# Second attention reordered and its FFN regrouped in a ViT tower kernel on one core

**Trace summary.** The page is one execution under the profiler, slowest core; times in us unless marked ns, Lnnn a source line. Parts: engine busy times, 40 slices in busy tenths (PEclk is TensorE's granted clock), DMA queues, the critical chain, the costliest instruction groups (busy, mean ns, idle before and its releaser), DMA issues.

```text
span 503.7 us, 9625 instructions
## 1 busy us (share of the span) xinstructions
PE 459.9 (91%) x3906; PEld 371.0 (74%) x3906; DVE 337.2 (67%) x768; ACT 178.6 (35%) x326; POOL 179.5 (36%) x194
## 2 busy tenths in 40 slices
PE   3999899999999999999999797898897779999995
PEld 1779899999456778777877686568797637777774
DVE  3996696674435775899997576091698485777423
ACT  3712312111444200577777166541231132333320
POOL 0023303221930000899897235215300461344301
PEclk9999999999999999999999998899999659999999
DMA  8970300000400187334345623360000300100001
GB/s 338 429 297 1 74 1 1 1 2 0 142 0 1 32 255 216 64 80 87 67 85 95 181 65 124 95 118 21 1 1 1 116 22 0 49 23 24 16 18 39
DMA packets 56054, 40.11 MB, mean 80 GB/s; under 512 B 30362, under 2 KB 53802, under 8 KB 55402
## 3 DMA queue, kind: packets, MB, share of 16 engines
q1 hardware_dynamic: 52698, 34.67, 24.6%
q10 hardware_dynamic: 3056, 4.33, 2.4%
q0 software_dynamic: 256, 0.49, 0.4%
HBM read 26.41 MB, written 13.07 MB: 78 GB/s over the span
## 4 chain that ended last, share of the span: by engine, by line
PE 75%; DVE 15%; issue 3%; DMA 3%; POOL 2%; ACT 2%; POOLq 0%; SPq 0%; DVEq 0%
PE bank L511 13%; PE bank L894 10%; PE bank L904 7%; PE bank L598 6%; PE bank L667 5%; PE bank L630 5%; PE bank L497 4%; PE bank L767 3%; PE bank L690 2%; PE bank L620 2%; PE bank L678 2%; PE bank L738 2%; PE bank L849 2%; PE bank L718 2%; PE bank L826 2%
## 5 line engine op out<-in xcount | busy, mean ns | idle before, releaser
L511 PE MATMUL bank<-arena_qk,arena_x 128*128 128x193 f32 x528 | 91.4, 332 | 2.3 <-DVE arena_x L962 1.6
L511 PEld LDWEIGHTS bank<-arena_qk,arena_x 128*128 128x128 f32 x528 | 88.1, 193 | 4.3 <-issue 3.9
L1557 POOL TENSOR_TENSOR arena_nn<-arena_nn,st 100x432 f32<-100x432 f32 x32 | 33.1, 1035 | 65.8 <-DVE st L1135 65.2
L894 PE MATMUL bank<-arena_ht,arena_qk 96*128 96x384 f32 x144 | 50.1, 506 | 1.3 <-ACT arena_ht L1465 1.3
L894 PEld LDWEIGHTS bank<-arena_ht,arena_qk 96*128 96x128 f32 x144 | 28.3, 199 | 20.6 <-issue 2.4
L1513 ACT ACTIVATE arena_x<-bank,bf1s 128x384 f32<-128x384 f32 x36 | 20.9, 580 | 55.5 <-PE bank L894 55.5
L904 PE MATMUL bank<-arena_qk,arena_x 128*128 128x192 f32 x216 | 37.1, 329 | 0.8 <-ACT arena_x L1513 0.7
L1452 ACT ACTIVATE arena_nn<-arena_nn 100x432 f32<-100x432 f32 x32 | 19.0, 594 | 52.6 <-POOL arena_nn L1557 52.6
L904 PEld LDWEIGHTS bank<-arena_qk,arena_x 128*128 128x128 f32 x216 | 35.0, 189 | 2.9 <-ACT arena_x L1513 2.6
L1563 POOL TENSOR_TENSOR arena_nn<-arena_nn,rs 100x432 f32<-100x432 f32 x32 | 34.5, 1080 | 1.2 <-DVE rs L1119 1.0
L667 PE MATMUL bank<-arena_qk 32*36 32x72 f32 x768 | 34.0, 403 | 0.8 <-DVE arena_x L1088 0.8
(11 more groups left out here) (192 smaller groups left out, 894.3 us busy)
## 6 DMA issues: line engine op xcount, KB each, us to landing
arena_x<-in_x SPq DMA_DIRECT2D x3, 1536.0 KB, 19.4
c_scratch<-arena_x SPq DMA_DIRECT2D x18, 216.0 KB, 3.7
arena_nn<-c_scratch SPq DMA_DIRECT2D x32, 121.5 KB
arena_x<-in_x ACTq DMA_DIRECT2D x3, 768.0 KB, 7.5
arena_ht<-in_wtok SPq DMA_DIRECT2D x4, 576.0 KB, 11.1
arena_x<-in_x SPq DMA_DIRECT2D x1, 2304.0 KB, 28.9
chosen_scratch<-arena_nn SPq DMA_DIRECT2D x2, 864.0 KB, 5.8
v_scratch<-arena_x ACTq DMA_DIRECT2D x6, 288.0 KB, 3.6
```

Source lines behind the costliest of these rows:

```text
L511: mm = pe.matmul(bank[:, b, c0:c0 + D + 1], xs[:, slot(r), c, u, :], vw[:, a, u, c, :], start=(first and c == 0), stop=(last and c == CH - 1))
L894: mm = pe.matmul(bank[:, 4 + u % 2, 0:CHUNK], wf[:, kk, W1 + k * P:W1 + (k + 1) * P], nt_[:, kk, i * CHUNK:(i + 1) * CHUNK], start=(kk == ...
L1557: pool.tensor_tensor(sv, sv, mx[0:100, n % NR, :].unsqueeze(2).to_broadcast([100, H, T]), ALU.subtract).then_inc(s_sub, 1)
```

**Timings so far.**

| | before |
|---|---|
| time, median of 3 (lowest to highest) | 507.97 us (504.83 to 509.53) |
| profiled execution: its time, its span | 505.5 us, 503.7 us |
| granted TensorE clock, mean | 0.971 |

**Computes.**

```python
# _L0_ffn_ref, hidden_states [64, 36, 192], H = 12, F = 768
normed = _ln(hidden_states, g1, b1)
scores = sigmoid(einsum('bld,d->bl', normed, Wr) + br)
k = max(1, int(round(0.15 * l)))                    # 5 tokens of each image
_, idx = top_k(-scores, k)
attn_mask = zeros((b, l), bool).at[arange(b)[:, None], idx].set(True)
q, kk, v = (normed @ W + bias for Wq, Wk, Wv), split into heads
probs = softmax(einsum('blhd,bmhd->bhlm', q, kk) / sqrt(dh))
attn_out = einsum('bhlm,bmhd->blhd', probs, v).reshape(b, l, d) @ Wo + bo
w = scores / (sum(scores, axis=1) + 1e-06)
pooled = einsum('bl,bld->bd', w, normed)
mix_out = (normed + scores[..., None] * pooled[:, None, :]) @ Wm + bm
h = hidden_states + where(attn_mask[..., None], attn_out, mix_out)
n2 = _ln(h, g2, b2)
out = _layernorm(hidden_states + h + gelu(n2 @ W1 + bf1) @ W2 + bf2)
```

**Patch.** Packed image rows: the two images of a pair take 36 + 36 rows of the probabilities and values instead of 64 + 36, and the zeroing on GpSimd is replaced by two smaller memsets on VectorE. The router product and its exponential come after the first key product. The nine mix products ahead of the pooled sums move behind them; the mix products now stand in five groups (4, 5, 3, 4, 2). Half of the pooled sums moves behind the transposes of the chosen rows. The masked queries are made straight from PSUM, six pieces on VectorE and six on ScalarE. The value bias goes through Wo once into the output bias. The chosen rows of the first three tiles come from one-hot products; the other tiles still come by way of memory. The clock-keeping products ahead of the second attention's transposes go. In the FFN, the 192 contraction rows become 128 and 64; the last 64 are held twice, on partitions 0 to 63 for one half of the columns and 64 to 127 for the other, and the six units of a block go in two groups of three, with FFN2 tiles of the block before in between. The diff, cut to its core:

```diff
-NMIX, NMIX2 = 9, 14
+MIXA, MIXB, MIXC, MIXD = 4, 9, 12, 16
...
+        n2a = aht[:, 0:TOK]
+        n2b = aht[:, TOK:2 * TOK]
+        n2s = aqk[:, 2 * TOK:2 * TOK + 4 * TPR * P].rearrange("p (s n o) -> p s n o", s=2, n=TPR)
...
-        W2X = 64 + T
+        W2X = 2 * T
...
+        QE_DVE = [(0, k) for k in range(6)]
+        QE_ACT = [(1, k) for k in range(6)]
...
             sp.wait_ge(sc_out, 48)
-            for i in range(4):
+            for i in range(1, GRID):
                 load_chosen(i)
             for n in range(NT):
-                if n in (0, TPR):
-                    load_chosen(4 + n // TPR)
...
-                if i == 1:
-                    pe.wait_ge(zz_ready, 1)
-                    pe.matmul(bank[:, 6, 0:T], ident2, zz[:, :, :].rearrange("p e n -> p (e n)"),
-                              start=True, stop=True).then_inc(z_ps, 1)
...
+                    if u == 0:
+                        pe.wait_ge(zz_ready, 1)
+                        pe.matmul(bank[:, 6, 0:T], ident2, zz[:, :, :].rearrange("p e n -> p (e n)"),
+                                  start=True, stop=True).then_inc(z_ps, 1)
...
-            for n in range(NMIX):
-                mix(n)
+            def pooled(m):
+                for n in range(NT):
+                    mm = pe.matmul(bank[0:HALF, 2, m * B:(m + 1) * B], norm[:, n, m * HALF:(m + 1) * HALF], pwd[:, n, :],
+                                   start=(n == 0), stop=(n == NT - 1))
+                return mm
...
             pe.wait_ge(oh_ready, 2)
             for m in range(2):
-                pe.matmul(bank[0:HALF, 4 + m, SLOT * B:(SLOT + 1) * B], brow_bc("b1")[:, m * HALF:(m + 1) * HALF], wdiag,
+                pe.matmul(bank[0:HALF, 2, (2 + m) * B:(3 + m) * B], brow_bc("b1")[:, m * HALF:(m + 1) * HALF], wdiag,
                           start=True, stop=True)
-            for m in range(2):
-                for n in range(NT):
-                    mm = pe.matmul(bank[0:HALF, 4 + m, NSEL * B:SLOT * B], norm[:, n, m * HALF:(m + 1) * HALF], pwd[:, n, :],
-                                   start=(n == 0), stop=(n == NT - 1))
+            pooled(0)
             pe.wait_ge(g_in, 48)
...
+            pooled(1).then_inc(pool_ps, 1)
             pe.wait_ge(z_exp, 1)
             pe.wait_ge(g_ready, 2)
...
-            pe.wait_ge(x2_ready, NMIX)
             pe.wait_ge(pg_ready, 1)
             for kk in range(2):
-                mm = pe.matmul(bank[:, 3, 0:D], gt[:, kk, NSEL:NSEL + 2, :].rearrange("p s b -> p (s b)"),
-                               wf[:, kk, WM:WM + D], start=(kk == 0), stop=(kk == 1))
+                pe.matmul(bank[:, 3, 0:D], gt[:, kk, NSEL:NSEL + 2, :].rearrange("p s b -> p (s b)"),
+                          wf[:, kk, WM:WM + D], start=(kk == 0), stop=(kk == 1))
+            for kk in range(2):
+                mm = pe.matmul(bank[:, 3, D:2 * D], bvb[:, kk, :], wf[:, kk, WO:WO + D], start=(kk == 0), stop=(kk == 1))
             mm.then_inc(pm_ps, 1)
-            for n in range(NMIX, NMIX2):
+            for n in range(MIXA):
                 mix(n)
-            pe.wait_ge(qe_ready, 7)
+            pe.wait_ge(qe_ready, 13)
...
+            for n in range(MIXA, MIXB):
+                mix(n)
             def turn2(k):
...
-                keep_clock(14 if k == 0 else 1, 4 + k % 2)
+                    pe.wait_ge(x2_ready, MIXB)
...
-            pe.wait_ge(ctx_ready, 2)
+            for n in range(MIXB, MIXC):
+                mix(n)
+            pe.wait_ge(c2_ready, PAIRS // 2)
             pe.wait_ge(pm_ready, 1)
             for k in range(3):
                 rows = P if k < 2 else B
                 for m in range(2):
-                    mm = pe.matmul(bank[0:rows, 3 + k, 0:D], o2t[:, m, :, :].rearrange("p s b -> p (s b)")[:, k * P:k * P + rows],
+                    mm = pe.matmul(bank[0:rows, (3, 6, 7)[k], 0:D], o2t[:, m, :, :].rearrange("p s b -> p (s b)")[:, k * P:k * P + rows],
                                    wf[:, m, WO:WO + D], start=(m == 0), stop=(m == 1))
                 mm.then_inc(as_ps, 1)
-            pe.wait_ge(as_ready, 3)
-            for n in range(NMIX2, NT):
+            pe.wait_ge(ohx_ready, 3)
+            for k in range(3):
+                rows = P if k < 2 else B
+                pe.wait_ge(as_ready, k + 1)
+                for n in range(TPR):
+                    mm = pe.matmul(bank[:, n, 0:D], ohx[0:rows, k, 2 * n:2 * n + 2, :].rearrange("p t b -> p (t b)"),
+                                   asel[0:rows, k, :], start=(k == 0), stop=(k == 2))
+                    if k == 2:
+                        mm.then_inc(sel_ps, 1)
+            for n in range(MIXC, MIXD):
                 mix(n)
             def n2_turn(i):
                 if i:
-                    pe.wait_ge(n2t_ready, 2 * i)
-                for n in range(TPR * i, TPR * i + TPR):
-                    pe.wait_ge(n2_ready, n + 1)
+                    pe.wait_ge(f1_ready, 6 * i - 2)
+                pe.wait_ge(n2_ready, (TPR + 1) * (i + 1))
+                for j in range(TPR):
                     for m in range(2):
-                        mm = pe.transpose(bank[0:HALF, 2 + m, n % TPR * P:n % TPR * P + P],
-                                          mrg[:, 2 + i % 2, n % TPR, m * HALF:(m + 1) * HALF], ident)
+                        mm = pe.transpose(bank[:, m, j * P:(j + 1) * P], n2s[:, i % 2, j, m * P:(m + 1) * P], ident)
                 mm.then_inc(n2_ps, 1)
-            def ffn1(i):
+            def ffn1(i, part):
                 pe.wait_ge(n2t_ready, 2 * (i + 1))
-                for k in range(FF // P):
-                    u = 6 * i + k
-                    if u >= 2:
-                        pe.wait_ge(f1_ready, u - 1)
-                    for kk in range(2):
-                        mm = pe.matmul(bank[:, 4 + u % 2, 0:CHUNK], wf[:, kk, W1 + k * P:W1 + (k + 1) * P],
-                                       nt_[:, kk, i * CHUNK:(i + 1) * CHUNK], start=(kk == 0), stop=(kk == 1))
+                units = range(3 * part, 3 * part + 3)
+                for k in units:
+                    if i or part:
+                        pe.wait_ge(f1_ready, 6 * i + k - 2)
+                    for h in range(2):
+                        pe.matmul(bank[:, 2 * (k % 3) + h, 0:HC], w1s[:, 0, k * P:(k + 1) * P],
+                                  n2a[:, i * CHUNK:(i + 1) * CHUNK].rearrange("p (j h b) -> p h j b", h=2, b=B)[:, h],
+                                  start=True, stop=False)
+                for k in units:
+                    for h in range(2):
+                        mm = pe.matmul(bank[:, 2 * (k % 3) + h, 0:HC], w1s[64 * h:64 * h + 64, 1, k * P:(k + 1) * P],
+                                       n2b[64 * h:64 * h + 64, i * CHUNK:(i + 1) * CHUNK].rearrange("p (j e b) -> p e j b", e=2, b=B)[:, h],
+                                       start=False, stop=True)
                     mm.then_inc(f1_ps, 1)
             def ffn2(n):
...
-            for i in range(1, GRID + 2):
-                if 1 <= i <= GRID:
-                    n2_turn(i - 1)
-                if i >= 2:
-                    for n in range(TPR * (i - 2), TPR * (i - 1)):
-                        ffn2(n)
-                if 1 <= i <= GRID:
-                    ffn1(i - 1)
+            n2_turn(0)
+            for n in range(MIXD, NT):
+                mix(n)
+            for i in range(GRID + 1):
+                if i < GRID:
+                    ffn1(i, 0)
+                if i:
+                    ffn2(TPR * (i - 1))
+                if i < GRID:
+                    ffn1(i, 1)
+                if i:
+                    ffn2(TPR * (i - 1) + 1)
+                if i + 1 < GRID:
+                    n2_turn(i + 1)
+                if i:
+                    ffn2(TPR * (i - 1) + 2)
...
+            for k in range(3):
+                step(dve.tensor_scalar(eqs[:, k, :], rowc[:, 0:2 * TPR], idxf[:, k:k + 1], None, ALU.is_equal))
+            settle()
+            for k in range(3):
+                dve.tensor_tensor(ohx[:, k, :, :], ident2[:, 0:B].unsqueeze(1).to_broadcast([P, 2 * TPR, B]),
+                                  eqs[:, k, :].unsqueeze(2).to_broadcast([P, 2 * TPR, B]), ALU.mult).then_inc(ohx_ready, 1)
...
-            dve.wait_ge(q2_sb, 2)
-            for k in range(6):
-                dve.tensor_scalar(qe[:, :, :, NSEL * k:NSEL * k + NSEL].rearrange("p m b s -> p m s b"), qs[:, :, :, :],
-                                  hmask[:, k:k + 1], None, ALU.mult).then_inc(qe_ready, 1)
+            for m, k in QE_DVE:
+                dve.wait_ge(q2_ps, m + 1)
+                dve.tensor_scalar(qe[:, m, :, NSEL * k:NSEL * k + NSEL].rearrange("p b s -> p s b"),
+                                  bank[0:HALF, 6 + m, 0:NSEL * B].rearrange("p (s b) -> p s b", b=B),
+                                  fcol("bq2", m), hmask[:, k:k + 1], ALU.add, ALU.mult).then_inc(qe_ready, 1)
             dve.wait_ge(pm_ps, 1)
+            bo2 = brow_bc("bo2")
```

(155 more changed lines are left out.)

69 lines of the change are left out of this document (26 added, 43 removed).

**Predicted.** From the key product on, mostly TensorE was taken to bind, with short stretches on VectorE and transfers. Gains of 2.7, 1.7, 5, 0.7, 1, 2 and 9 us, about 22 from 508, gave 486 us, range 478 to 495.

**Outcome.** Change in run time: -3.0%.

| | before | after |
|---|---|---|
| time, median | 508.2 us (504.83 to 509.53, 4 runs) | 492.28 us (491.59 to 493.79, 4 runs) |
| ratio, 95% interval | | 0.9701 [0.9648, 0.9753] |
| profiled execution: its time, its span | 505.5 us, 503.7 us | 493.79 us, 492.0 us |

The kernel is 3% faster, 15.9 us by the medians. The two profiled executions lie only 11.7 us apart in their spans. Part of that is the granted clock of the key products: the 24 of them took 16.2 us in the profiled execution before and 20.7 us in the one after, where the clock was 0.51 for their first 10 us.

The account below looks back on a forecast made before the run.

Parts of the forecast that it names:

- The FFN, forecast at 9 us: FFN blocks: half-height products on disjoint row halves overlap, so a block takes 6.2 us, 1.5 less, 9 us over six.
- The strongest case against it: FFN: half-height passes run one after another, 8.2 us a block; with a low clock, near 514 us; slower by over 1%: 0.03.
- The mix products and the router, forecast at 2.7 us: Ahead of the pooled sums: nine mix products (5.96 us) move into later gaps, the router's result then binds; 2.7 us gained.
- Masked queries, forecast at 1.7 us: Query product to scores: half-size pieces on two engines take about 3 us, 4.2 us with four mix products; 1.7 us gained.
- Value bias, clock-keeping products and the clock, forecast at 3.7 us (0.7, 1 and 2): No separate value bias 0.7 us; fewer clock-keeping products about 1 us; mix products filling idle time where the clock fell 2 us.
- Chosen rows, forecast at 5 us: Ahead of the FFN: one-hot products, about 1 us, replace transfers of 2.83 and 2.86 us; with merges prepared ahead, 5 us.

Follow-up runs that it names:

- three later runs of the new order: The kernel after with one change each: FFN1's half-height products on one row half (0.9947), GpSimd's memset put back (0.9763), chosen rows by memory again (0.9772).

**Why the time came out as it did.**

**The main cause.** The kernel went from 508.2 to 492.3 us (ratio 0.970) mostly by two things, each shown by undoing it. One is the FFN's first product with its 64 leftover contraction rows held twice, so that products for two column halves run on two row halves of the array at once: twelve half-height instructions take 1.18 us, and with both halves put on the same rows 2.14 us, and the kernel 504.9 us (ratio 0.995). The other is where the mix products stand. Nine of them left the chain ahead of the pooled sums and fill gaps behind the query product and the scores; put back ahead, with the gaps left empty, the kernel took 507.4 us (ratio 1.002), with the old clock-keeping products in the gap behind the scores 495.5 us (0.979). These prices don't add up to the gain, as each undoing makes something slower than it was before the change: FFN1 takes 8.2 us a block then (7.74 before), and the gap has no filler at all. Smaller, and seen in its stretch only: without a memset on GpSimd the key products began 3.3 us earlier. The earlier router product, the split pooled sums, the packed image rows, the value bias and the FFN's order were not undone one by one; what they are worth each is not shown.

**The FFN, forecast at 9 us.** Right in its mechanism and its size. The forecast took the overlap of row halves from column halves that ran at twice the rate in the trace before, 6.2 us a block. It came to 6.26 us (1.95 + 1.18, twice) for 7.74: 1.48 us, 8.9 over six blocks. From the first FFN1 product to the last FFN2 product 8.5 us fell away. That this is so near 9 is in part chance: the stretch also gained 1.5 us of clock (the first block's FFN1 took 10.56 us before where the next took 7.74, and 7.55 us after where the next took 6.26), and lost 1.3 us in which TensorE waits for ScalarE's two copies ahead of the second block, and some 0.5 us in FFN2 (6.28 us a block instead of 6.2). VectorE, for which the forecast had 12 us of work a block, has 9.2 us beside TensorE's 13.2, so it does not set the pace there. The strongest case against it, that the half-height passes run one after another, did not happen; the run that put both halves on the same rows shows that it would have eaten most of the gain (ratio 0.995). The Trainium skill, TensorE: Matmul & The Clock Gate, section The mechanism, has matmuls on different row groups of the array overlap; by that statement the forecast step holds, and the trace agrees (0.098 us an instruction, against 0.178 on one row half).

**The mix products and the router, forecast at 2.7 us.** The query product ended 6.1 us earlier. The forecast had the router's result come to bind, a little earlier than before, once the nine mix products had left. In the profiled execution after it did not bind: the indices were ready at 330.4 us instead of 336.9, and TensorE came to the pooled sums only at 337.9, with no wait, since the first 10 us of the key products ran at half clock. In three later runs of the new order, whose key products took 16.0 to 16.4 us, the transfer of the chosen rows did end last, by 0.1 to 0.8 us. So that step holds where the clock is full, and the term that was mis-sized is how much earlier the router comes. For it there are two reasons. Counted from the first key product, the indices were ready after 16.4 us before and after 12.0 to 12.5 us in those three runs, with the router's product and its exponential placed behind the first key product. And a GpSimd memset had held up what comes ahead. Before, at 305.7 us, ahead of the stretch that the forecast looked at, a memset of 32 x 6144 elements ran beside three VectorE normalisations, which took 5.92 us instead of 0.96, and the key products began at 320.5 us; after, without it, at 317.1. With that one memset put back the 5.92 us came back exactly. The Trainium skill, SBUF — State Buffer, section Who interferes with whom, names `tensor_scalar` among the VectorE operations that can contend with GpSimd for a shared port pair, where the later one blocks until the first is done; the trace agrees that one blocks for the other, 5.21 us of memset within 5.92 us, but in the records the VectorE instruction that blocked starts 0.02 us ahead of the memset.

**Masked queries, forecast at 1.7 us.** Nothing came: 6.0 us from query product to scores before, 6.1 after. The step that failed is that the pieces would take 3 us on two engines, and the scores follow 4.2 us behind the query product. A piece of half the size was not half the time: six pieces took 4.19 us on ScalarE and 4.04 on VectorE, 0.7 us each, where the full-size piece had taken 0.89 us. Two mix products (1.57 us) then still stood ahead of the scores, held by ScalarE, which copies their banks only after its six pieces.

**Value bias, clock-keeping products and the clock, forecast at 3.7 us (0.7, 1 and 2).** The sum came near, 3.1 us from the scores to the end of the chosen rows' output product, but not item by item. 2.2 of them are that product itself, 2.19 us at full clock for 4.41. Another 2.2 us are the step from the last context to it (2.0 us instead of 4.2), where VectorE no longer adds the value bias (0.7 us). The 1 us for fewer clock-keeping products did not come: from the first score to the end of the contexts it took 27.5 us instead of 26.3, with VectorE's work on the contexts in the chain of waits. That mix products would fill the idle time in which the clock falls was right; how much hangs on it the forecast did not see. The gap behind the scores needs some filler: without any, TensorE idled 3.2 us there, ran at half its clock for about 30 us, and the kernel lost 11 to 12 us. The mix products replace the 14 clock-keeping ones and do useful work at it.

**Chosen rows, forecast at 5 us.** Lost at this place: from the end of the output product to the first FFN1 product 14.8 us, 13.9 before. The one-hot products themselves work; with the rows read back from memory the stretch from the output product's start to the first FFN1 product took 2.9 us more, and the kernel 494.1 us (ratio 0.977). The step that failed is that the merge and the FFN would follow at once. GpSimd had four additions to mix products ahead of the power step that the merge needs, and the variance waited 1.9 us. With the power step first that stretch was 3.6 us shorter; more than the wait, since behind the shorter idle time the transposes took 0.87 us instead of 1.54 and the two mix products 1.72 instead of 2.56, at a higher clock. The kernel then took 489.6 us, but its ratio, 0.967, is not clear of 0.970. The rest of the forecast 5 us went three ways: the merge starts 2.8 us behind the output product where it was 6.4, since the one-hot products take 3.3 us and not about 1; a copy of 0.7 us stands ahead of the transposes; and two mix products stand ahead of the FFN, 2.6 us at half clock, where TensorE had waited 1.2 us for ScalarE.

**The tail, not in the forecast at all.** It costs 5.1 us, from TensorE's last product to the end 10.2 instead of 5.2. The last block's normalisation now stands behind the output normalisation of the block before, so VectorE adds the last FFN2 product 1.5 us after it is done (483.28 and 481.76) instead of 0.3. And six tiles' stores, not three, are left for the end; each moves at 46 to 47 GB/s, 96 KB in 2.1 us, so the store queue ends 6.5 us after VectorE, 2.6 before. With those stores in halves, on two queues, the gap was 2.55 us, and the DMA share reached 0.77. The Trainium skill, DMA: Bandwidth & Descriptors, section Why a DMA increments its semaphore by 16 and not by 1, says that the number of DMA engines for a transfer is the largest up to 16 that divides the slowest dimension of both its sides; these stores have two positions outermost. The trace agrees: a DMA share of 0.14 is 2.2 of 16 engines while they run.

**The whole.** The forecast was 486 us in a range of 478 to 495; the time lies 6 us over the 486 and within the range, although the chosen rows and the masked queries brought nothing and the tail cost 5.1 us, because the mix products' term came out at more than twice its size. By stretches of the profiled pair (spans 503.7 and 492.0 us), what was forecast and missing (5 + 0.9 for the chosen rows, 1.8 for the masked queries, 5.1 for the tail, 1.1 for the FFN and for the value bias and the clock: 13.9 us) was partly made up by the mix products' 3.4 us more, which leaves 10.5 of the 22 us missing in this pair; the medians, with the key products' clock varying between executions, lie 15.9 us apart. That the time fell into the range is partly luck: of the 6.1 us up to the query product, 3.3 us are the earlier start of the key products without the memset, which the forecast had not priced. And the key products' clock, 4.5 us in the profiled execution, hid part of the gain: with full clock there, in the run with FFN1 on one row half, the query product ended at 342.3 us and not at 347.4.

**What to carry to other kernels.**

A contraction that doesn't fill the array can keep its rest twice, on two row halves, and run two column halves at once; price it from any pair of half-array products in the trace. Before taking work out of a gap, ask what the granted clock does without it: useful products that can go anywhere belong into the gaps where TensorE waits. And when an output step moves one block later, or an engine gets side work ahead of a step that others need, read the end of the kernel and that engine's queue anew, since 5 and 2 us went there.

**What was not expected of the hardware.**

- The clock can stay at its lower level while TensorE is busy all the time: with nine mix products ahead of the pooled sums and nothing in the gap behind the scores, after 3.2 us of idle time, transposes of 128 columns and products of 64 columns ran back to back for 20 us, 10.00 of 10 us busy, at a granted clock of 0.50 (1.2 of 2.4 GHz); the same products ran at 1.00 where the gap ahead had been filled.
- A GpSimd memset on 32 partitions stopped VectorE while it ran: 5.92 instead of 0.96 us for three instructions, in two kernels alike.
- Masking writes whose neighbouring elements land 32 elements apart cost 0.7 us for 96 x 320 elements on either engine, where VectorE took 0.89 us for twice as many. Their source was PSUM, and SBUF for the larger ones; which of size and source counts was not tried.
